# A bfloat16 copy of all experts' down weights in DRAM, and a fourth row buffer, in a mixture-of-experts layer

**Profiler page.** How to read it: one execution, slowest core, us unless ns; L and a number is a source line. 1 busy time by engine, 2 the same in 40 slices (tenths; PEclk the granted TensorE clock), 3 DMA queues, 4 the chain that set the end, 5 groups by cost and what they waited for, 6 DMA issues and landing times.

```text
span 2730.7 us, 30487 instructions; the slowest of 8 cores (2638.0 to 2730.7 us)
## 1 busy us (share of the span) xinstructions
PE 1774.7 (65%) x9739; PEld 840.1 (31%) x9739; DVE 923.8 (34%) x1599; ACT 522.7 (19%) x846; POOL 791.6 (29%) x800
## 2 busy tenths in 40 slices
PE   0478955766878767852474589665678687878700
PEld 0233322333433333321222233232334333333300
DVE  1575311111212112228647673211112122212256
ACT  0500111211212212212335001011112122212200
POOL 2001033434544445520000000133445354545300
PEclk9989988888988889975685799888889899999955
DMA  9203269999797997987711004499997986988798
GB/s 206 72 1 53 52 136 183 201 182 176 165 182 168 181 186 150 192 192 268 222 31 62 1 12 93 81 185 186 195 191 156 173 159 145 203 184 186 168 309 305
DMA packets 128360, 422.73 MB, mean 155 GB/s; under 512 B 60864, under 2 KB 60992, under 8 KB 110290
## 3 DMA queue, kind: packets, MB, share of 16 engines
q0 software_dynamic: 102288, 328.51, 60.7%
q1 hardware_dynamic: 25922, 92.28, 9.8%
HBM read 1361.18 MB, written 117.44 MB: 541 GB/s over the span
## 4 chain that ended last, share of the span: by engine, by line
DMA 35%; PE 30%; DVE 14%; issue 9%; POOL 5%; another core or an unknown queue 5%; ACT 1%; DVEq 1%; POOLq 0%; SPq 0%; ACTq 0%
DMA xln<-xln_d,rowi 17%; DMA xg<-xln_d,rowi 11%; PE pa L350 5%; PE pa L341 5%; PE pb L325 5%; DVE x_sb L798 4%; DMA wT<-pout_d 4%; PE pb L287 4%; PE pa L271 3%; PE pa L261 3%; PE pb L302 2%; POOL wT L996 2%; POOL pout_d L1005 1%; DMA x_sb<-x 1%
## 5 line engine op out<-in xcount | busy, mean ns | idle before, releaser
L996 POOL DMA_INDIRECT wT<-wch,idxwi x288 | 287.9, 1000 | 572.5 <-PE pb L287 199.7
L988 POOL DMA_INDIRECT xln<-xln_d,rowi x128 | 129.7, 1013 | 722.5 <-issue 316.9
L341 PE MATMUL pa<-wT,xgT 128*128 128x512 bf16 x1152 | 286.9, 394 | 78.1 <-DVE xgT L763 72.1
L325 PE MATMUL pb<-wT,hfm 128*128 128x512 bf16 x1152 | 314.1, 422 | 8.1 <-DVE hfm L771 4.8
L771 DVE COPY hfm<-pb 128x512 bf16<-128x512 bf16 x192 | 81.5, 425 | 657.5 <-PE pb L311 482.6
L350 PE MATMUL pa<-wT,xgT 128*128 128x512 bf16 x1152 | 273.9, 381 | 0.0
L784 DVE TENSOR_TENSOR sG<-pa,sG 128x512 bf16<-128x512 f32 x192 | 132.7, 691 | 362.3 <-PE pa L350 207.5
L763 DVE COPY xgT<-pb 128x1024 bf16<-128x1024 bf16 x192 | 131.4, 684 | 352.0 <-PE pb L302 339.1
L302 PE MATMUL pb<-ident,xln 128*128 128x128 bf16 x1024 | 87.9, 236 | 241.6 <-DMA xln<-xln_d,rowi 236.3
L902 ACT COPY spool<-pb 128x512 f32<-128x512 f32 x192 | 110.6, 587 | 545.4 <-PE pb L325 533.8
L902 ACT COPY xfm<-pb 128x512 f32<-128x512 f32 x192 | 110.6, 587 | 493.3 <-PE pb L325 466.6
(11 more groups left out here) (181 smaller groups left out, 1937.8 us busy)
## 6 DMA issues: line engine op xcount, KB each, us to landing
wT<-pout_d SPq DMA_DIRECT2D x32, 2048.0 KB, 9.7
wT<-wsh POOLq DMA_DIRECT2D x4, 3072.0 KB, 27.4
x_sb<-x SPq DMA_DIRECT2D x4, 2048.0 KB, 20.8
xln_d<-xln SPq DMA_DIRECT2D x32, 256.0 KB, 2.0
y<-x_sb SPq DMA_DIRECT2D x16, 512.0 KB, 10.6
wT<-wch,idxwi POOLq DMA_INDIRECT x288
xln<-xln_d,rowi POOLq DMA_INDIRECT x128
xfm<-wch,idxwi POOLq DMA_INDIRECT x96
```

The lines of the kernel that those rows point to most:

```text
L325: i_ = te.matmul(pD[h2][:, 0:512], hT[k % 2][:, 128 * c:128 * (c + 1)], wL[b][:, o:o + 512], start=(c == 0), stop=(c == IC - 1))
L341: i_ = te.matmul(pGU[k % 2][:, 0:512], xT[:, 128 * kk:128 * (kk + 1)], wL[b][:, 512 * kk:512 * (kk + 1)], start=(kk == 0), stop=(kk == KC ...
L996: g.indirect_dma_start(out=wL[b][:, WCOL[part][0]:WCOL[part][1]], out_offset=None, in_=wch[part], in_offset=IndirectOffsetOnAxis(idxwi[:, ...
```

**Starting point.**

| what | value |
|---|---|
| time, median of 3 runs | 2715.68 us (2709.03 to 2742.84) |
| the profiled execution | 2732.28 us, span of its slowest core 2730.7 us |
| spans of the 8 cores | 2638.0 to 2730.7 us |
| TensorE busy | 65% of the span |
| VectorE / ScalarE / GpSimd busy | 34% / 19% / 29% |
| moved by this core's DMA | 422.73 MB, mean 155 GB/s |
| chain that ended last | DMA 35%, TensorE 30%, VectorE 14% |
| largest parts of that chain | gathered rows, `xln<-xln_d,rowi` 17% and `xg<-xln_d,rowi` 11% |

**Computes.**

```python
x = x + 0.5 * ffn(layernorm(x))      # 32 experts of width 512, top 4 of 32, plus shared experts
x = x + attention(layernorm(x))      # one causal head of 128
x = x + 0.5 * ffn(layernorm(x))

# ffn
topk_idx, topk_w = route(tokens)                       # 4 experts for each token
hidden = silu(tokens @ gate_w.T) * (tokens @ up_w.T)   # per chosen expert
expert_out = hidden @ down_w.T
mixed = (expert_out[chosen] * topk_w).sum()
shared = (silu(h @ sg.T) * (h @ su.T)) @ sd.T
return mixed + shared
```

**Patch.** At the start of the program GpSimd issues 32 transfers that copy every expert's down weights from float32 in DRAM to a bfloat16 table in DRAM, behind the loads of the input and of the shared weights. The gathers of down weights read that table, in both blocks; in the first they are held until the table is complete. At the start of a sparse stage the four gate and up gathers are now issued ahead of the four down gathers. A fourth row buffer is taken from the second half of `hfm`, and the rows of tile m+5 are issued at the head of step m, ahead of the gate and up weights of tile m+4.

```diff
-XB = 3
+XB = 4
+    wcache = nc.dram_tensor("wcache", [NR * 128, 4096], BF16, kind="Internal").ap()
-    xg = [xln[:, 0:1024], xln[:, 1024:2048], xg2[:, :]]
+    xg = [xln[:, 0:1024], xln[:, 1024:2048], xg2[:, :], hfm[:, 1024:2048]]
...
+    def pool_convert(g):
+        for e in range(NR):
+            g.dma_start(out=wcache[128 * e:128 * (e + 1), :],
+                        in_=wch[1][128 * e:128 * (e + 1), :]).then_inc(S["w_cv"], 16)
+
-    def pool_sp_w(g, k, bound, part):
+    def pool_sp_w(g, inv, k, bound, part):
         b = k % NL
         j = PL * b + k // NL
+        src = (wch[0], wcache)[part]
         g.indirect_dma_start(
-            out=wL[b][:, WCOL[part][0]:WCOL[part][1]], out_offset=None, in_=wch[part],
+            out=wL[b][:, WCOL[part][0]:WCOL[part][1]], out_offset=None, in_=src,
...
-        for k in range(XB):
+        for k in range(XB - 1):
             pool_sp_x(g, inv, k, bound)
         for k in range(NL):
             if k == 0:
                 g.wait_ge(S["sh_d"], 64 * inv + 32)
             elif k == 2:
                 g.wait_ge(S["sh_d"], 64 * inv + 64)
-            pool_sp_w(g, k, bound, 0)
-            pool_sp_w(g, k, bound, 1)
+                pool_sp_x(g, inv, XB - 1, bound)
+            pool_sp_w(g, inv, k, bound, 0)
+        if inv == 0:
+            g.wait_ge(S["w_cv"], 16 * NR)
+        for k in range(NL):
+            pool_sp_w(g, inv, k, bound, 1)
         pool_sp_x(g, inv, XB, bound)
         for m in range(NSCHED):
             J = NSCHED * inv + m
+            if m + XB + 1 < NSCHED:
+                pool_sp_x(g, inv, m + XB + 1, bound)
             if m + NL < NSCHED:
                 g.wait_ge(S["sp_u"], J + 1)
-                pool_sp_w(g, m + NL, bound, 0)
-                pool_sp_x(g, inv, m + NL, bound)
+                pool_sp_w(g, inv, m + NL, bound, 0)
             if m >= 1:
                 if m - 1 + NL < NSCHED:
                     g.wait_ge(S["sp_d"], 2 * J)
-                    pool_sp_w(g, m - 1 + NL, bound, 1)
+                    pool_sp_w(g, inv, m - 1 + NL, bound, 1)
                 pool_sp_out(g, inv, m - 1, bound)
...
     def pool_program(g):
         pool_setup(g)
+        pool_convert(g)
```

More of the change, by code:

```diff
@@ L38 @@
     "rt_mm", "rt_sg", "rt_sel", "rt_rk", "rt_ab", "rt_r", "rt_row",
-    "w_sh0", "w_sh1",
+    "w_sh0", "w_sh1", "w_cv",
     "sh_g", "sh_u", "sh_act", "sh_mul", "sh_d", "sh_acc",
-    "sp_x0", "sp_x1", "sp_x2", "sp_tr", "sp_xt",
+    "sp_x0", "sp_x1", "sp_x2", "sp_x3", "sp_tr", "sp_xt",
     "sp_wg0", "sp_wg1", "sp_wg2", "sp_wg3",
```

**Effect.** The edit cost 7.9% of the run time.

The changed kernel takes 2949.27 us (median of 4 runs) against 2725.69 us: a ratio of 1.079, with a 95% interval of 1.072 to 1.086. It is about 8% slower. The ratio leaves out two of the changed kernel's runs, in which one die's cores took longer at a lower clock, so it is not quite the quotient of the two medians.

A forecast was written before the change was run, and what follows sets the result against it. Transfers were taken to bind the two expert stages. From 2715.7 us, 180 off for shorter stages and 20 added for slower row stores and later down weights gave 2555 us, range 2470 to 2640.

The forecast's parts named there:

- The step that failed: Start and layer norm: copy falls into stretches with 222 us free; 20 us charged for slower row stores and later down weights.
- The copy's time: Copy to the table at the start: 67 MB fetched at 345 GB/s, about 195 us, ending near 300 us before experts start.
- The strongest way to the other side: Copy at a third of the rate, 600 us, holds first expert loads about 300 us: near 2840 us; slower had chance 0.04.
- The gain of the table: Both expert stages, about 1580 us: shorter by 170 to 190 us with bfloat16 down weights.
- Transfer time itself: Both expert stages: bfloat16 down weights save 72 MB of fetching, 208 us of transfer time at 345 GB/s.
- The step too far: Expert stages: 240 us shorter at an unchanged DMA share, TensorE 90% busy; at 85% busy, 170 to 190 us.
- The rows: Expert stages: issuing rows earlier moves TensorE's wait, about 350 us, to the gate matmul; one down product runs ahead, no more.

**Why the prediction was wrong.**

**Main cause of the outcome.** The copy of the table made the first layer norm 292 us longer: its row stores landed after 57.3 us instead of 2.0, because they shared the DMA engines with the copy's large transfers, and the layer norm has two row buffers and waits for each store. With the copy alone added to the kernel before, the time rose by 10.6%. With the copy in eight times as many transfers, stores landed after 11.8 us and the kernel became 1.8% faster than before; with the copy behind the layer norm, 1.3% faster.

How the copy delays a store is shown only in part. The copy has 48 packets per transfer (1536 more in the software queue, for 32 transfers), three on each of 16 engines, so about 310 us / 96 = 3.2 us each by estimate, and a store of 128 rows has 8 row writes on each engine. Eight turns of 3.2 us are 26 us, and a store was done about every 29. By the Trainium skill, "DMA: Bandwidth & Descriptors", section "Queues, rings and completion order", an engine takes turns between its queues and drains a whole packet before it switches; that stores landed after 11.8 us instead of 57.3 with smaller pieces agrees with that in direction. It does not in size: the copy in pieces has 144 packets per transfer, nine on each engine, and took about 343 us, so by the same estimate 0.15 us each and 1.2 us for eight turns, where a store was done about every 6 us. So the size of the pieces decides, but that a store waits for one packet of the copy with each of its own is not shown; how many pass was not measured by itself.

**The step that failed.** The prediction put the copy into a stretch in which transfers were 20% busy and charged 20 us for slower row stores and for later down weights together. The term measured about 300 us: with the changed kernel the first sparse stage began 303 us later. Free transfer time was there, but the layer norm in it depended on the delay of each small store, not on the rate. The trace of before had shown this in small: two stores beside the shared weights took up to 20.5 us instead of 2.0, and ScalarE waited for them.

**The copy's time.** It was put at 195 us, from 67 MB fetched at 345 GB/s, the rate of the hardware queue. It took about 310 us: 33.6 MB written, about 108 GB/s, with the engines full. Placed behind the layer norm it ran from 107 to about 416 us, so even without the store delay it did not end before the first sparse stage, which started some 75 us late.

**The strongest way to the other side**, a slower kernel, was told as a slow copy, 600 us long, that holds the expert loads queued behind it by about 300 us. In the changed kernel nothing of that delay is left to see: the copy had landed near 390 us, and the first row gathers were issued at 534 us, right behind the routing (core 4). Where the stores are not slowed, with the copy late or in pieces, the delay exists and is 70 to 76 us. That its 300 us are also about the measured delay of the first sparse stage, 303 us, is luck: that delay came through the layer norm, which neither the sum nor this sentence had.

**The gain of the table.** It was put at 170 to 190 us over both sparse stages. Measured (all 8 cores, mean of both stages together): 110 us in the changed kernel, 117 and 126 with the copy late or in pieces. Transfer time itself did fall as foretold and more: on core 4 the software queue was busy 1673 us before and 1751 us after; the copy's own part, from the run that only added it (1985 us), is 312 us, so the gathers dropped by 234 us (208 predicted). The step too far was to let the stages shorten at a nearly unchanged DMA share, with TensorE 85% busy. Most of the first sparse stage on core 0, at nearly the same granted clock, first before, then with the copy late (length, busy us and instructions of TensorE, its weight loads, VectorE, ScalarE and GpSimd, then TensorE clock, DMA share, GB/s):

```profile
350.00:1140.00 790.00, 589.87 (x3323) 295.63 (x3385) 164.20 (x282) 166.08 (x282) 369.97 (x368) 0.88 0.90 180
430.00:1170.00 740.00, 584.10 (x3340) 288.48 (x3341) 159.11 (x278) 163.25 (x277) 367.64 (x365) 0.89 0.85 199
```

The DMA share fell from 0.90 to 0.85, and TensorE rose from 75% to 79% only; the means of all cores and both stages are the same but for 0.01. What TensorE still waited for is the gate and up weights, which the change leaves at float32: 195 us of 229 on core 4 of the changed kernel. That these loads come in bursts that a lower mean load does not shorten was not tested. Nor was it followed up that with the copy late or in pieces the second stage, far from the copy, gained 76 and 84 us, where half of the forecast is 85 to 95, and the first only 42 and 43.

**The rows.** That issuing the token rows earlier would only move TensorE's wait from the rows to the weights was right: with the row buffer and the order alone, TensorE waited 387 us for weights where it had waited 392 us for rows, and the time was 0.8% longer.

**Open.** The stretch between the sparse stages grew by 18 us in the mean in the profiled execution of the changed kernel. It goes with TensorE's granted clock there: 549 and 552 us on the two cores with 0.76 in this stretch, 572 to 577 us on the four cores with 0.68; with the copy late or in pieces, the same instructions took 548 us in the mean at 0.76 to 0.77. Why the clock was lower is not known.

**What to carry to other kernels.**

Before filling idle DMA time with a bulk transfer, look for small transfers in that stretch that somebody waits for, and read their landing time beside any bulk load that the trace already has; a low DMA share says nothing of their delay. If the bulk must go there, cut it into small pieces or hold it until the small ones are done: the same bytes then delayed the stages behind them by 70 to 76 us instead of about 300. A wait that names one transfer may belong to the one issued ahead of it; count what the queue has to move, not the name.

**What the runs showed of the hardware.**

The copy from DRAM to DRAM with a cast filled the engines (share 0.97 to 1.04) at only 103 to 119 GB/s written (row stores and other small transfers of the same time included), where the sparse stage before, most of whose bytes are gathers that cast into SBUF, moved 172 GB/s at 0.86. Eight times as many transfers slowed it little (103 to 112 GB/s, complete near 421 us instead of 390), but GpSimd then stood still for 213 us between them, in two gaps in which it waited for nothing that the profile shows ("issue"); this is the wait ahead of these transfers between 0 and 500 us, core 4:

```profile
L997 POOL DMA_DIRECT2D wcache<-wch x256: 517/518/1087, 49.1 to 392.8; - x128
...
  issue: 213.2, 2
```

So the row gathers, which GpSimd issues behind these transfers, came at 394 us, though the routing's row numbers were ready at 291 us.
